# A two-layer decoder on eight cores: attention scores from split halves on four row tiles, without placed stacks

## The chip, the cores and the metric

The kernel runs on one Trainium2 chip as the same program on all 8 cores. Each core computes one of the 8 sequences (256 tokens of 512 features) by itself; the cores share only the memory that the weights come from. The metric is the device time of the slowest core in microseconds. A profile is one execution of one core, taken by the hardware profiler.

## The reference

Six blocks in a row, each added to x after a layer norm of x: attention 0 (causal, 16 heads of 32), a feature attention against a context, an fp8 MLP with a tanh GELU (2048 hidden), attention 1 (not causal, other weights), a head attention against the same context, and a mixture of experts (8 routed, 2 picked, and a shared one). The two attentions are where the change is:

```python
q, k, v = (hidden @ Wq + bq, hidden @ Wk + bk, hidden @ Wv + bv)     # per head: 256 x 32
scores = einsum('bhqd,bhkd->bhqk', q, k) / sqrt(32)                  # attention 0: causal mask
probs = softmax(scores, axis=-1)
out = einsum('bhqk,bhkd->bhqd', probs, v) ... @ Wo + bo
```

fp32 accuracy is reached with bf16 matmuls: a number is split into an upper bf16 half and a lower one, and a product is the sum of three (upper by upper, upper by lower, lower by upper).

## The kernel before

**Order of work.** No scheduler runs on the chip. `PLANS` (from line 101) holds for each phase (attn0, feature, mlp, attn1, head, experts) a list of items for PE, ACT and DVE; Pool has one list for the whole program. Each engine takes its items strictly in order and waits at each on semaphores. SyncE (`load_sync`, L468) issues all DMAs in order, also waiting in order.

**Weights.** Weights arrive as fp32 in three staging slots (`stage`, slot n % 3), each load in two halves. Loads 0 to 3 are the q, k, v and output weights of attention 0, loads 4 to 11 the MLP's, 12 to 15 the four of attention 1, and from 16 the experts'. An item `Lnnh` converts half h of load nn: ACT writes the upper halves (L443), DVE (L454) or Pool (L465) the lower ones; the MLP's become fp8 in one step. A slot may be loaded again only when the load before it is converted: `load(n)` waits for load n-3, for half after half if both have the same size, and for both halves before its first if they differ (as load 16 does from load 13). ACT's item `L16h` waits for load 16 to land (`wait_landed`, L410).

**Pool's list** holds constants, the norm's power step (`N`), lower halves, the selection matrix (`S`, three long instructions, L567 to L572), the lower half of the context (`C`), the bias addition (`B`) and `y3`, a hold: Pool waits there until both normalised tiles of attention 1 are ready.

**Attention** takes the 16 heads as four groups g of four heads r. Items: `T` transposes the normalised tiles and splits them. `Pwg` projects (w=0: q, w=1: k) 128 columns, 12 matmuls of 256 columns (L721); ACT adds the bias and writes the upper half (L843), DVE the lower (L897), both into `split`. `Vk` projects values (DVE adds their bias, L903). `Zwgk` places: matmuls with a 0/1 matrix `place` (L695) write for each head the three 32-row slices (upper, upper, lower for q; upper, lower, upper for k) above each other, so that one matmul over 96 rows gives all three products of a score; ACT or DVE copies the stack to SBUF. `Sgk` computes scores of two heads into two banks (L751, mask L754), DVE takes the row maxima of each (L917 to L921) and negates and splits them (L927, L930). `Rgk` transposes the maxima to rows (L765), ACT copies them into rows 96 and 97 of the q stack (L853), against rows of ones in the k stack; so `Bgpk`, the transposed scores (L779), come out with the maximum subtracted. ACT takes the exponentials (L862), `Wgk` sums values and denominators on four column tiles (L799), `Qg` divides (DVE: a reciprocal, L939, and a product, L941), `Cg` splits the heads (ACT L868, DVE L945), `Og` projects the output (L812), and `A` adds it to x (L951). The PSUM banks: two for S, two for B, one for sums, one for the maxima, two for T, P, V and Z.

`keep_warm` (`H`, L620) and `warm_in_chain` (`k`) issue filler matmuls on the identity. In the MLP, DVE's `f` copies half a gate tile out of PSUM (L1206), `p` and `t` are the polynomial, ACT's `q`, `h`, `a` are square, tanh and fp8 rounding (L1187).

## Time and profile before

| | |
|---|---|
| median of 3 timed runs | 373.91 us (373.74 to 398.42) |
| the profiled execution | 370.26 us |
| its span, first to last instruction, slowest core | 368.5 us (cores: 361.4 to 368.5) |
| busy: PE, DVE, ACT, Pool | 323.4, 245.1, 191.6, 85.8 us |
| chain that ended last, by engine | PE 64%, DVE 17%, DMA 7%, ACT 6%, POOL 3% |

Times in rows are us from the span's start. A row of a timeline is: start, duration, engine, line, operation, output<-inputs, shape, count of merged instructions, and in brackets how long the engine had stood idle before and what ended the wait. The duration of a merged PE row includes the pipeline of its last matmul, so the pace of matmuls is read from start to start of following rows. A row of the chain of waits is: start, length, engine, tile and line, count. A row of the table of stretches is: stretch, its length, then busy time of PE, weight loads, DVE, ACT and POOL (with counts), TensorE's granted clock, the DMA engines' busy share, and GB/s. The stages are, by the chain: attention 0 to about 79 us, the feature attention to 98, the MLP to 132, attention 1 to 192, the head attention to 246, the experts to the end.

### The profile page before, as it was taken

Reading aid. Unit: us, or ns where it says so; the run is one execution under the profiler, and the core shown is the slowest. Engines: PE = TensorE matmul, PEld = TensorE weight load, DVE = VectorE, ACT = ScalarE, POOL = GpSimd, SP = SyncE. Lnnn points to the kernel's source line nnn. Section 1 sums busy time; section 2 is a strip of 40 time slices with the busy share of each in tenths; the row PEclk is TensorE's granted clock in tenths of the full one; section 3 lists DMA queues with packets and bytes.
Section 4 is the critical chain, followed back from the end, with each engine's and each line's share of the span. In section 5 each row is a group of like instructions: output and inputs, shape, how many; then the busy total and the mean of one; then the engine's idle time right before and its main releaser. Section 6 shows DMA issues by size and latency. Waiting matters only on the chain.

```text
span 368.5 us, 6827 instructions; the slowest of 8 cores (361.4 to 368.5 us)
## 1 busy us (share of the span) xinstructions
PE 323.4 (88%) x2752; PEld 215.6 (59%) x2752; DVE 245.1 (66%) x438; ACT 191.6 (52%) x292; POOL 85.8 (23%) x72
## 2 busy tenths in 40 slices
...
GB/s 145 340 221 311 270 293 325 144 191 313 128 152 2 1 2 103 304 116 2 3 2 0 0 3 68 167 197 85 2 2 158 186 130 213 279 235 2 0 2 57
DMA packets 10847, 47.48 MB, mean 129 GB/s; under 512 B 1584, under 2 KB 1584, under 8 KB 10816
## 3 DMA queue, kind: packets, MB, share of 16 engines
...
q14 instruction: 9, 0.07, 0.1%
HBM read 45.64 MB, written 0.52 MB: 125 GB/s over the span
## 4 chain that ended last, share of the span: by engine, by line
PE 64%; DVE 17%; DMA 7%; ACT 6%; POOL 3%; issue 2%; SPq 1%; ACTq 0%; DVEq 0%; POOLq 0%
PE bank L1545 20%; PE bank L1558 10%; PE bank L695 5%; DMA sb_stage<-mlp_w 4%; PE bank L1338 4%; PE bank L624 3%; PE bank L799 3%; DMA sb_stage<-attn_w 3%; PE bank L721 3%; POOL sb_wreg L465 2%; PE bank L1333 2%; PE bank L1031 2%; PE bank L779 2%; DVE sb_negmax L927 2%; PE bank L812 1%
## 5 line engine op out<-in xcount | busy, mean ns | idle before, releaser
L465 POOL TENSOR_TENSOR sb_wreg<-sb_stage,sb_wreg 128x1024 bf16<-128x1024 f32 (+1 forms) x14 | 33.8, 2428 | 95.1 <-ACT sb_wreg L443 93.7
L443 ACT CAST sb_wreg<-sb_stage 128x1024 bf16<-128x1024 f32 (+1 forms) x28 | 33.6, 1228 | 23.8 <-DMA sb_stage<-attn_w 14.7
L1545 PE MATMUL bank<-sb_yhi_reg,sb_freg 128*128 128x256 bf16 x256 | 44.9, 273 | 0.7 <-DVE sb_ylo_reg L1618 0.7
L1545 PE MATMUL bank<-sb_ylo_reg,sb_freg 128*128 128x256 bf16 x128 | 34.9, 273 | 0.0
L1545 PE MATMUL bank<-sb_yhi_reg,sb_wreg 128*128 128x256 bf16 x192 | 33.8, 273 | 0.0
L602 POOL TENSOR_TENSOR sb_rstd<-sb_var,sb_neghalf 128x1 f32<-128x1 f32 x12 | 8.2, 680 | 107.6 <-DVE sb_var L590 107.6
L721 PE MATMUL bank<-sb_yhi_reg,sb_wreg 128*128 128x256 bf16 x128 | 24.2, 283 | 9.3 <-DVE sb_ylo_reg L892 8.4
L624 PE MATMUL bank<-sb_ident 128*128 128x128 bf16 x456 | 28.4, 222 | 3.2 <-DVE sb_bn L586 3.2
L624 PEld LDWEIGHTS bank<-sb_ident 128*128 128x128 bf16 x456 | 26.8, 99 | 5.4 <-DVE sb_bn L586 4.0
L1545 PEld LDWEIGHTS bank<-sb_yhi_reg,sb_freg 128*128 128x128 bf16 x256 | 25.0, 98 | 4.3 <-DVE sb_ylo_reg L1618 0.9
L1545 PE MATMUL bank<-sb_ylo_reg,sb_wreg 128*128 128x256 bf16 x96 | 26.2, 273 | 0.0
L465 POOL TENSOR_TENSOR sb_freg<-sb_stage,sb_freg 128x1536 bf16<-128x1536 f32 x6 | 19.9, 3332 | 22.1 <-ACT sb_freg L443 22.1
L443 ACT CAST sb_freg<-sb_stage 128x1536 bf16<-128x1536 f32 x16 | 23.0, 1471 | 2.0 <-DMA sb_stage<-moe_w 1.8
L695 PE MATMUL bank<-sb_split,sb_place 128*96 128x256 bf16 x128 | 19.9, 286 | 4.4 <-DVE sb_split L897 3.3
L454 DVE TENSOR_TENSOR sb_freg<-sb_stage,sb_freg 128x1536 bf16<-128x1536 f32 x10 | 17.5, 1756 | 8.6 <-ACT sb_freg L443 8.6
L454 DVE TENSOR_TENSOR sb_wreg<-sb_stage,sb_wreg 128x1536 bf16<-128x1536 f32 (+1 forms) x14 | 22.3, 1605 | 0.5 <-ACT sb_wreg L443 0.4
L1600 ACT CAST sb_work<-sb_work 128x256 bf16<-128x256 f32 x28 | 11.1, 402 | 22.1 <-DVE sb_work L1674 19.1
L1594 ACT ACTIVATE sb_work<-bank 128x256 f32<-128x256 f32 x28 | 10.6, 381 | 22.7 <-PE bank L1545 22.7
L1416 DVE TENSOR_REDUCE sb_rowmax<-bank 128x1 f32<-128x512 f32 x32 | 20.2, 681 | 2.4 <-PE bank L1311 2.0
L1558 PE MATMUL bank<-sb_freg,sb_work 128*128 128x512 bf16 x96 | 21.7, 380 | 0.0
L862 ACT ACTIVATE sb_work<-bank 128x512 f32<-128x512 f32 (+1 forms) x32 | 16.4, 542 | 9.4 <-PE bank L782 4.5
L1545 PEld LDWEIGHTS bank<-sb_yhi_reg,sb_wreg 128*128 128x128 bf16 x192 | 18.8, 98 | 3.0
...
## 6 DMA issues: line engine op xcount, KB each, us to landing
...
sb_bias_v<-attn_bv SPq DMA_DIRECT2D x1, 512.0 KB, 11.7
sb_bias_o<-attn_bo SPq DMA_DIRECT2D x1, 512.0 KB, 13.4
...
```

The costliest lines, as they stand in the source:

```text
L443: nc.scalar.copy(there[0], whole).then_inc(s.hi[n], 1)
L454: nc.vector.tensor_tensor(there[1], whole, there[0], ALU.subtract).then_inc(s.lo[n % SLOTS][part], 1)
L465: nc.gpsimd.tensor_tensor(there[1], whole, there[0], ALU.subtract).then_inc(s.lo[n % SLOTS][part], 1)
L624: nc.tensor.matmul(bank[:, 0:P], m.ident16[:, :], m.ident16[:, :], start=True, stop=True)
L695: ins = nc.tensor.matmul(out, stat, mov, start=(n == 0), stop=(n == len(terms) - 1))
L721: ins = nc.tensor.matmul(bank[:, 0:S], stat, mov, start=(c == 0 and n == 0), stop=(c == KC - 1 and n == 2))
L862: nc.scalar.activation(a.prob[:, g % 2, k, 2 * pair:2 * pair + 2, q0:S], a.B[k][:, :].rearrange("p (j n) -> p j n", j=2)[:, :, q0:S], ACT.Exp,
L1338: ins = nc.tensor.matmul(dst[32 * r:32 * r + 32, :], stat(r), h.prob[:, k, r, :], start=(k == 0), stop=(k == KC - 1))
L1416: nc.vector.tensor_reduce(m.rowmax[:, half, at:at + 1], h.A[n % 3][:, :], AX.X, ALU.max).then_inc(s.ha_free, 1)
L1545: ins = nc.tensor.matmul(bank[t % 2][:, 0:S], w[which][:, c, :], y[:, c, :], start=(c == 0 and k == 0), stop=(c == KC - 1 and k == 2))
L1558: ins = nc.tensor.matmul(x.O[i][:, :], hid[t % 4][:, rows], w3[w], start=(t == 0 and k == 0), stop=(t == TILES - 1 and k == 2))
L1600: nc.scalar.copy(x.h_hi[t % 4], x.hid[t % 4]).then_inc(s.hid_hi, 1)
```

## The change

The score products are made without the stacks. A head's q and k lie on 32 partitions of `split`, so each of the three terms is a matmul over 32 rows, and four heads sit on four row tiles, each with a bank of its own. The items are regrouped: `Sg` and `Bg` are now the whole group (24 matmuls each), a new item `Mg` subtracts the maxima by a product of ones (8 matmuls), `Rg` is one transposition per query tile, `Z` of the attentions is gone, `Eg r` (ACT) are the exponentials of a head, `Sg r` and `Mg` on DVE the maxima and their negation. Masks are one matmul per head for both diagonal blocks. The banks: X (four) serve S, P (banks 0 and 1 by w), T and V (2 and 3), sums (2), maxima rows (3) and the output; Y (four) serve B. Values leave PSUM by ACT without a bias; their bias is added when the heads are split. The q and k weights are laid out in column halves, so that groups 0 and 1 need only the first half of each load. Load order at the start, and all lists up to attention 1, are new; loads 9 to 15 are converted later than before, and Pool takes more lower halves. Head attention and experts keep their lists.

```diff
     "attn0": {
         "PE": """
+T0 T1 H H H P00 P01 P10 P11 S0 B0 P02 P12 R0 S1 M0 V0 R1 B1 M1 V1 S2 W0 P03 P13 R2 B2 M2 S3 W1 R3 B3 M3 W2 O0 O1
+W3 O2 O3
         "ACT": """
+T0 T1 L000 P00 L010 P01 L001 P10 P11 L011 L020 P02 L021 P12 R0 E00 E01 E02 E03 L030 V0 R1 E10 E11 E12 E13 L031 V1
+L040 P03 P13 c0 R2 E20 E21 E22 E23 L050 C0 c1 R3 E30 E31 E32 E33 C1 L060 L080 C2 C3
         "DVE": """
+Y0 Y1 T0 T1 L000 P00 L010 P01 P10 P11 S00 S01 S02 S03 M0 P02 P12 S10 S11 S12 S13 M1 L041 L051 S20 S21 S22 S23 M2
+P03 P13 Q0 L061 S30 S31 S32 S33 M3 L070 L071 C0 Q1 C1 L081 Q2 C2 Q3 C3 A0 N0 A1 N1
     "feature": {
         "ACT": """
-y0 y1 L120 L121 e0 e1 e2 e3 L130 L131 L140 L141
+y0 y1 L090 L100 L110 e0 e1 e2 e3
         "DVE": """
-Y0 Y1 y0 y1 m0 m1 d0 m2 d1 m3 d2 d3 L130 L131 A0 N0 A1 N1
+Y0 Y1 y0 y1 L091 L101 L111 m0 m1 d0 m2 d1 m3 d2 d3 A0 N0 A1 N1
     "mlp": {
         "ACT": """
-T0 T1 f00 f01 q0 f10 f11 q1 h0 f20 f21 q2 h1 f30 f31 q3 a0 h2 a1 h3 a2 a3 O0 O1 L160 L161 L150 L151
+T0 T1 f00 f01 L120 q0 L121 f10 f11 q1 h0 f20 f21 q2 h1 L130 f30 f31 q3 a0 L131 h2 a1 h3 L140 a2 L141 a3 O0 O1 L150
+L151 L160 L161
         "DVE": """
-Y0 Y1 f00 f01 f10 p00 p01 f11 ...
+Y0 Y1 f00 f01 L120 f10 L121 p00 p01 f11 ...
     "attn1": {
         "PE": """
+H H k0 k1 H k2 T0 T1 H P00 P10 P01 S0 B0 P11 R0 S1 M0 V0 R1 B1 M1 P02 V1 P12 S2 W0 R2 B2 M2 P03 P13 S3 W1 R3 B3
+M3 O0 W2 O1 W3 O2 O3
         "ACT": """
+T0 T1 P00 P10 P01 P11 R0 E00 E01 E02 E03 V0 R1 E10 E11 E12 E13 P02 V1 P12 R2 E20 E21 E22 E23 C0 P03 P13 R3 C1 E30
+E31 E32 E33 C2 C3 L180
         "DVE": """
+Y0 Y1 T0 T1 P00 P10 P01 S00 S01 S02 S03 M0 P11 S10 S11 S12 S13 M1 P02 P12 S20 S21 S22 S23 M2 Q0 C0 P03 P13 S30 S31
+S32 S33 M3 Q1 C1 w Q2 C2 Q3 C3 A0 N0 A1 N1
     "program": {
         "Pool": """
-I M N0 L010 L011 K L020 L021 B0 C0 C1 S N1 y1 L120 L121 N2 N3 y3 L140 L141 L150 L151 L160 L161 B1 N4 y4 L180 L181
+I M K N0 y0 L001 L011 L020 L021 L030 L031 B0 C0 Z S C1 N1 N2 N3 y3 L130 L131 L140 L141 L150 L151 B1 L160 L161 N4 y4
...
-    for n in range(SLOTS):
-        load(n)
-    sp.dma_start(m.bias_qk[:, :, :], dram["attn_bqk"]).then_inc(s.bias_in, 16)
-    sp.dma_start(m.bias_v[:, :, :], dram["attn_bv"].partition_broadcast(P)).then_inc(s.bias_in, 16)
+    load(0, [0])
+    sp.dma_start(m.bias_qkv[:, :, :], dram["attn_bqkv"]).then_inc(s.bias_qkv_in, 16)
+    load(1, [0])
+    for n in range(2):
+        load(n, [1])
+    load(2)
...
+    def scores(g):
+        item = f"S{g}"
+        for w in range(2):
+            wait_fill(f"P{w}{g}")
+        for r in range(G):
+            wait_taken(item, r)
+            wait_reduced(item, r)
+        wait_divided(item)
+        wait_row_taken(item)
+        q, k = a.parts
+        for qc in range(NT):
+            at = a.of_queries(qc)
+            for n, (x, y) in enumerate(three(q[0], q[1], k[0], k[1])):
+                for r in range(G):
+                    ins = nc.tensor.matmul(a.X[r][:, at], x[heads[r], g, qc * P:(qc + 1) * P],
+                                           y[heads[r], g, 0:at.stop - at.start], start=(qc == 0 and n == 0),
+                                           stop=(qc == NT - 1 and n == 2 and not a.causal))
+                    if qc == NT - 1 and n == 2 and not a.causal:
+                        ins.then_inc(s.a_full, 1)
+        if a.causal:
+            if g == 0:
+                pe.wait_ge(s.constants, MASKS)
+            for r in range(G):
+                nc.tensor.matmul(a.diagonal(a.X[r]), m.ident16[:, :], m.mask_qk[:, :, :], start=False, stop=True)\
+                  .then_inc(s.a_full, 1)
...
+    def subtract_maxima(g):
...
+        pe.wait_ge(s.negrow_ready, base + g + 1)
+        for kt in range(NT):
+            at, q0 = a.of_keys(kt), a.first_query(kt)
+            for r in range(G):
+                ins = nc.tensor.matmul(a.Y[r][:, at], m.ones16[heads[r], :], m.negrow[heads[r], g % 2, q0:S], start=False,
+                                       stop=(kt == NT - 1))
+                if kt == NT - 1:
+                    ins.then_inc(s.b_full, 1)
...
+            half, cols = g // 2, slice(g % 2 * P, (g % 2 + 1) * P)
+            if g % 2 == 0:
+                pe.wait_ge(*converted(s, a.weights + w, half))
```

`wait_taken(item, bank)` waits until the fills issued into that bank are split or copied out, `wait_reduced` until the maxima of the scores in it are taken, `wait_divided` until the sums issued so far (bank 2) are divided, `wait_row_taken` until the maxima rows (bank 3) are copied out. `values(g)` waits for `wait_reduced` of bank 2, `wait_divided` and all four exponentials.

## Rows read from the trace of the kernel before

**Rows 1.** Table of stretches: first projection, attention 0, attention 1.
```profile
17.30:20.00 2.70, 2.63 (x13) 1.92 (x14) 2.62 (x2) 2.56 (x3) 2.64 (x3) 0.50 0.92 334
...
17.30:78.50 61.20, 52.59 (x495) 36.15 (x496) 47.44 (x86) 37.01 (x61) 21.98 (x21) 0.92 0.88 261
140.30:192.20 51.90, 47.59 (x431) 31.10 (x432) 36.22 (x64) 22.94 (x44) 13.96 (x7) 1.00 0.30 94
```

**Rows 2.** Chain of waits: an output tile added, projections, narrow matmuls of the experts.
```profile
78.55 0.70 DVE sb_x L951
...
140.30 4.11 PE bank L721 x36
...
260.00 0.78 PE bank L1513 x32
```

**Rows 3.** PE timeline: sums on four column tiles, then the output projection.
```profile
73.76 0.40 PE L799 MATMUL bank<-sb_work 128*32 128x128 f32 x8
73.98 0.40 PE L799 MATMUL bank<-sb_work,sb_ones 128*32 128x128 f32 x8
74.31 0.61 PE L812 MATMUL bank<-sb_wreg,sb_heads_hi 128*128 128x512 bf16 x2
```

**Rows 4.** DVE timeline: maxima of two heads, their negation, a division.
```profile
173.38 1.28 DVE L921 TENSOR_REDUCE sb_rowmax<-bank 128x2 f32<-128x512 f32 x2
174.69 0.17 DVE L927 TENSOR_SCALAR sb_negmax<-sb_rowmax 128x4 bf16<-128x4 f32 x1
...
187.52 1.76 DVE L939 RECIPROCAL sb_work<-bank 128x256 f32<-128x256 f32 x1 [0.90 <-PE bank L799]
189.32 0.42 DVE L941 TENSOR_TENSOR sb_work<-bank,sb_work 128x256 f32<-128x256 f32 x1
```

**Rows 5.** ACT timeline: four exponentials of attention 1.
```profile
183.57 2.30 ACT L862 ACTIVATE sb_work<-bank 128x512 f32<-128x512 f32 x4
```

**Rows 6.** ACT timeline: the first two conversions of weights.
```profile
10.00 1.04 ACT L443 CAST sb_wreg<-sb_stage 128x1024 bf16<-128x1024 f32 x1 [7.92 <-DMA sb_stage<-attn_w]
12.98 1.04 ACT L443 CAST sb_wreg<-sb_stage 128x1024 bf16<-128x1024 f32 x1 [1.93 <-DMA sb_stage<-attn_w]
```

**Rows 7.** PE timeline: the first projection and the first score of attention 0.
```profile
17.36 0.37 PE L721 MATMUL bank<-sb_yhi_reg,sb_wreg 128*128 128x256 bf16 x1 [7.33 <-DVE sb_ylo_reg L892]
...
29.64 0.22 PE L751 MATMUL bank<-sb_kreg,sb_qreg 96*128 96x128 bf16 x1
```

**Rows 8.** Timeline of all engines around the selection matrix.
```profile
63.97 3.31 DVE L927 TENSOR_SCALAR sb_negmax<-sb_rowmax 128x4 bf16<-128x4 f32 x1
...
64.82 2.44 POOL L567 MEMSET sb_selreg<- 128x2816 bf16 x1
```

**Rows 9.** ACT timeline: a first exponential of the feature attention; two expert conversions.
```profile
89.48 0.69 ACT L1051 ACTIVATE sb_work<-bank,sb_small 128x512 f32<-128x512 f32 x1 [1.09 <-DVE sb_small L1073]
...
132.60 2.86 ACT L443 CAST sb_freg<-sb_stage 128x1536 bf16<-128x1536 f32 x2
```

**Rows 10.** DVE timeline: two lower halves of weights; a gate copy of the MLP.
```profile
95.51 2.36 DVE L454 TENSOR_TENSOR sb_wreg<-sb_stage,sb_wreg 128x1024 bf16<-128x1024 f32 x2 [0.38 <-ACT sb_wreg L443]
...
110.53 0.69 DVE L1206 CAST sb_work<-bank 128x512 bf16<-128x512 f32 x1 [1.05 <-PE bank L1142]
```

**Rows 11.** ACT timeline: the last two fp8 roundings of the MLP.
```profile
127.03 1.06 ACT L1187 ACTIVATE sb_heads_lo<-sb_work 128x1024 fp8e4<-128x1024 bf16 x1 [0.27 <-DVE sb_work L1233]
128.81 1.06 ACT L1187 ACTIVATE sb_heads_lo<-sb_work 128x1024 fp8e4<-128x1024 bf16 x1 [0.73 <-DVE sb_work L1233]
```

**Rows 12.** POOL timeline, four lower halves after the hold y3.
```profile
137.34 8.37 POOL L465 TENSOR_TENSOR sb_wreg<-sb_stage,sb_wreg 128x1024 bf16<-128x1024 f32 x4 [0.66 <-DVE sb_y L595]
```

**Rows 13.** ACT timeline: the two transposed tiles of attention 1 are copied.
```profile
138.14 1.07 ACT L838 CAST sb_yhi_reg<-bank 128x512 bf16<-128x512 f32 x2 [0.78 <-PE bank L641]
```

**Rows 14.** SyncE timeline: the four DMAs of loads 16 and 17.
```profile
97.95 44.48 SPq L482 DMA_DIRECT2D sb_stage<-moe_w  x4
```

**Rows 15.** Table of stretches, the last us in which load 16 moves.
```profile
104.00:105.00 1.00, 1.00 (x16) 0.82 (x13) 0.00 (x0) 1.00 (x2) 0.00 (x0) 1.00 1.01 416
```

More of the change, by code:

```diff
@@ L686, in attention_tensor, with three @@
     base = a.units
+    heads = [slice(HD * r, HD * r + HD) for r in range(G)]
+    def three(hi_a, lo_a, hi_b, lo_b):
+        return (hi_a, hi_b), (hi_a, lo_b), (lo_a, hi_b)
     def wait_fill(item):
@@ L786, in values @@
[L786 to L800 removed]
+            rows_i = slice(at[0] * P, (at[0] + 1) * P)
@@ new lines, in values @@
+    def values(g):
+        if g == 0:
+            for k in range(NT):
+                wait_fill(f"V{k}")
+        wait_reduced(f"W{g}", 2)
+        wait_divided(f"W{g}")
+        pe.wait_ge(s.exp_done, (base + g + 1) * G)
+        for k in range(NT):
+            at, q0 = a.of_keys(k), a.first_query(k)
+            for dst, is_num in ((a.num, True), (a.den, False)):
+                for r in range(G):
+                    h = (g * G + r) * HD
+                    stat = a.vals[:, k, h:h + HD] if is_num else m.ones[:, :]
+                    ins = nc.tensor.matmul(dst[heads[r], q0:S], stat, a.prob[:, g % 2, r, at],
+                                           start=(k == 0 and is_num), stop=(k == NT - 1 and not is_num))
@@ new lines, in take_values, with rows, exponentials @@
+    def take_values(k):
+        f = Fill(layer, f"V{k}")
+        act.wait_ge(s.f_full, f.full)
+        nc.scalar.copy(a.vals[:, k, :], a.X[f.bank][:, :]).then_inc(s.f_free[f.bank], 1)
+    def rows(g):
+        act.wait_ge(s.mrow_full, base + g + 1)
+        nc.scalar.copy(m.negrow[:, g % 2, :], a.mrow).then_inc(s.negrow_ready, 1)
+    def exponentials(g, r):
+        if g >= 2:
+            act.wait_ge(s.pv_done, base + g - 1)
+        act.wait_ge(s.b_full, (base + g) * G + r + 1)
+        nc.scalar.activation(a.prob[:, g % 2, r, 0:a.width], a.Y[r][:, 0:a.width], ACT.Exp, scale=a.scale)\
+          .then_inc(s.exp_done, 1)
@@ L866, in upper_heads @@
     def upper_heads(g):
         act.wait_ge(s.heads_ready, base + g + 1)
-        nc.scalar.copy(m.heads_hi[:, g, :], a.heads[:, g % 2, :]).then_inc(s.heads_upper, 1)
-    steps = {"R": rows, "B": exponentials, "C": upper_heads}
+        nc.scalar.activation(m.heads_hi[:, g, :], a.heads[:, g % 2, :], ACT.Identity,
+                             bias=m.bias_qkv[:, layer, 2 * KC + g:2 * KC + g + 1]).then_inc(s.heads_upper, 1)
+    steps = {"R": rows, "E": exponentials, "C": upper_heads, "V": take_values}
```

393 lines of the change are left out of this document (185 added, 208 removed).

## The prediction

> **What bounds the kernel now.** I read the profiled execution's stages first. The two attention stages take 61.2 and 51.9 us, and PE is busy in 52.6 and 47.6 of them [rows 1]; DVE, with 47.4 and 36.2, is not far behind. Then the chain of waits, for the pace of matmuls: 36 of 256 columns take 4.11 us of chain, of which the last one's pipeline is about 0.2, so 107 ns each [rows 2]. Then the timelines of ACT, Pool and SyncE between the MLP and attention 1, since the change moves conversions there. What the reader is to see: both attention stages are PE-bound on average, but each step also passes maxima, transposition, exponentials and division, and ACT, DVE, Pool and SyncE each work strictly in order, so one late load stops everything behind it.
>
> **PE work removed.** Placement is 16 matmuls of 256 columns per group, 16 x 0.107 = 1.7 us; their stacks cost 4 copies on ACT or DVE. Row transpositions fall from 8 to 2. Score products were 8 matmuls of 96 or 98 rows plus masks in each direction, 0.86 us in attention 1.
>
> **PE work added.** Each direction is now 24 matmuls of 32 rows. The kernel before has no row tiles, so their pace is bounded. Below: matmuls of 8 columns with a full 128-column weight load follow each other in 0.78 us / 32 = 24 ns [rows 2], so 24 of them need at least 0.59 us. Above: without any overlap 107 ns each, 2.57 us in attention 1. The nearest row is the sums on four column tiles: 8 matmuls of 128 columns from 73.76 to 73.98, 27.5 ns each [rows 3]. I take 27.5: 0.66 us, with four double masks 1.1 us in attention 0; the maxima product, 8 matmuls, 0.22 us. Between a tiled and a full matmul the row shows 74.31 - 73.98 - 8 x 0.0275 = 0.11 us [rows 3]; I count half of some four to six such changes per group on the path, +1.2 us in attention 0 and +0.8 in attention 1 (between 0 and twice that). The Trainium skill, "TensorEngine Tiling (Array Packing)", section Tiling Modes, Key Properties, speaks against the change here: changing the tiling mode drains the engine; the 0.11 us row agrees. The skill's "TensorE: Matmul & The Clock Gate", Part 3, gives 3.07 times for four row tiles of 512 columns; by that a group of four 256-column matmuls would be an estimated 0.14 us instead of 0.11, some +1.3 us for each attention stage.
>
> **Attention 0, walked.** The first projection waited until 17.36, because ACT took three conversions ahead of the transposed tiles. Now the tiles go first, and P00 needs only half a load: landed at 10.0, upper half 1.04 [rows 6], lower half 1.2 (half of 2.36) [rows 10], so P00 starts at 12.4. L010 waits for ACT behind P00; P10 starts at 16.75, P11 at 19.3, and S0, after P11 is split, at 21.9, against 29.6 before [rows 7]: 7.7 us earlier. But the banks now tie the groups together: S(g+1) needs all four X banks. S0 ends 23.0; four maxima take some 2.3 us, the negation 0.4 [rows 4] plus 1.2 behind Pool's conversions; P12 must be split; R0 is copied by ACT at 28.0, S1 starts at 28.2. Then V0 waits for S1's maxima, V1 for the rows, ACT takes V1 after E1 and L031: S2 at 39.2. W0 waits for the third maximum, then P03, P13, and S3 for Q0: 49.6. M3 and L070 meet Pool's selection matrix: before, a 0.17 us negation took 3.31 there, while Pool's 2.44 us memset ran [rows 8], and I let them lose 3 in all, about what that row lost. Q1 ends at 62.6, W2, O0, O1, Q2 (reciprocal and product, 2.2 [rows 4]), W3 at 66.7, Q3 70.4, C3, O3: the first output tile is added at 72.2, with the mode changes 73.4, against 78.55 [rows 2]. So **-5.1 us** (bounds: -10 if Pool costs nothing and the half steps hide; -1 if the lead is eaten).
>
> SyncE: one 512 KB transfer less, and the small bias ahead of the others. Loads 9 to 11 are issued at some 65 us (after L060, L070, L080), 4.7 MB, which at 300 to 400 GB/s land by 79 to 82.
>
> **Feature attention.** Three 1.43 us conversions on ACT (4.4 us) stand ahead of the first exponential, three on DVE ahead of the first maximum. The cover is PE's scores: before, two conversions of 1.04 us stood there, and ACT still waited 1.09 us, for DVE, until 89.48 [rows 9]. The loads land just in time; I take 0, and up to +4 if the cover is gone. L130 and L131 leave the end of DVE's list, where they were hidden.
>
> **MLP.** L120 and L121 are new on both engines ahead of DVE's continuous polynomial. DVE had 1.05 us of waiting before the copy at 110.53 [rows 10]; with 1.2 us each, the second after ACT's L121, the polynomial starts 2.6 us later, and it runs without gaps to the end. L140 and L141 stand before a2 and a3 on ACT, which waited only 0.27 and 0.73 us [rows 11]: two times 1.04 less about 1.0 makes +1.1. **+3.7 us** (bounds +1 and +5).
>
> **The late load: the largest term.** ACT's last MLP items are L160 and L161; behind them in its queue stand T0 and T1 of attention 1, and behind those every projection. L160 waits for load 16 to land. SyncE issues it only when both halves of load 13 are converted (slot 16 % 3 = 13 % 3, sizes differ). Before, load 13 was converted in the feature attention, and load 16 went out at 97.95 [rows 14]. Now its lower halves are Pool's, behind the hold y3, that is, not before attention 1's tiles are normalised: 137.34 in the time of before, at which Pool starts there now too [rows 12]. Two of its conversions are 8.37 / 2 = 4.2 us. The very same pair held load 17 before: SyncE's four DMAs end at 97.95 + 44.48 = 142.4 [rows 14]. Load 16 took from 97.95 until 105.0 to land, the last us at 416 GB/s [rows 15]: 7.05 us. The second cast ends 1.43 later [rows 9]. From 137.34: 4.2 + 0.1 + 7.05 + 1.43 = 12.8, where ACT copied T0 after 0.8 [rows 13]. **+12.0 us** (bounds +9 with the transfer undisturbed and +15 with eight cores at once). Late next are the projections: PE stands idle about 9 us there. The granted clock after 7.33 us of idleness [rows 7] was 0.50, 1.2 of 2.4 GHz, for 13 matmuls in 2.7 us [rows 1], 1.3 lost: **+1.4 us** (0 to 3).
>
> **Attention 1, walked** from P00: P10 1.3, P01 2.6, split at 5.1, S0 5.2, four maxima (0.64 each, half of 1.28 [rows 4]) until 8.65, negation 9.05, R0 copied 9.95, S1 10.0; V0 waits for S1's third maximum, 12.9; R1, B1, M1 16.9, P02, V1, P12; S2 23.4 after P12's split; W0 26.2; P03, P13; S3 33.5; W1 36.4, R3, B3, M3 39.2, O0; Q1 40.6, only then C1 and E3 on ACT (2.3 us [rows 5]); W2 40.6, O1, Q2 44.8, W3, O2, Q3 49.0, C3, O3; first tile added at 50.8, +0.8 for mode changes, against 51.9 [rows 1]. So **-0.3 us** (-5 to +4): the removed PE work becomes waiting on maxima and divisions. Pool's B1 and L16 are through before M0.
>
> **Sum**: -5.1 + 0 + 3.7 + 12.0 + 1.4 - 0.3 = +11.7 us. Head and experts keep their lists and waits: their loads follow Pool as before. The profiled execution took 370.26, so 382.0; the median of the runs shown is 3.65 above it, so **385.5 us**.
>
> **Rivals.**
> - *The lead is kept.* If attention 0 keeps the 7.7 us of its first scores and both stages shrink by the placement's 4 x 1.7 = 6.8 us besides, the sum is -7.7 - 6.8 - 6.8 + 3.7 + 12.0 + 1.4 = -4.2: 369.7. For it: PE's busy share before [rows 1]. Against: after S0, S1 waits for DVE and ACT, not PE. It decides if S(g+1) is not held by the maxima and the splits. This one ends not slower. 0.16.
> - *The late load hurts nobody*: if load 16 had landed before the tiles are transposed, terms 12.0 and 1.4 fall away, -1.7: 372.2. Against: the order of Pool's items. 0.07.
> - *Row tiles don't overlap* (the change doesn't do what it says): +1.9 us on each of seven products on attention 1's path, +1.3 on attention 0's, +0.6 for each M: 13.4 + 9.1 + 5 = 27.5 more, 413. Against: the column tiles' pace [rows 3]. 0.06.
> - *The clock falls inside the attentions.* PE now has waits of 2 us between short bursts, with some 35 us of work in 51; if half of it ran at the lower level, attention 1 alone gains 8 us: 394. For it: the mean clock of 0.92 in attention 0 before [rows 1]. 0.11.
> - Forecast 0.60.
>
> About 2% (7.5 us) is what a measurement of this kernel tells from no change: the bounds are 366.4 and 381.4. The forecast's terms leave about one in seven of it under 381.4, so slower 0.52 + 0.06 + 0.11 + 0.02 = 0.71, same 0.24, faster 0.05 (out of the first rival). The range leaves out the serial case and the lower half of the first two rivals: 373 to 396.
>
> **What would show it.** SyncE's two DMAs of load 16 directly after Pool's second conversion behind y3, and ACT idle on that load for about 10 us before it casts; T0's copy 12 us after the tile is ready; PE at clock 0.5 after it. First score of attention 0 near 22 and first output tile near 73; 24 score matmuls of a group in 0.7 us, at 27 ns; attention 1 from first projection to first tile still near 52. The prediction falls if load 16 lands early, if S(g+1) follows S(g) within 5 us throughout, or if row tiles run at 107 ns.

## The result, and the profile after

The changed kernel is slower: 396.3 us median of 4 runs (390.47 to 402.18), against 373.83 us for the kernel before, timed beside it. Some executions of every program on eight cores run with one die at a lower clock, here the two longest of the four (400.41 and 402.18 us); they are left out of the ratios, and the ratio is **1.051**, with a 95% interval of 1.044 to 1.057, that is, 16 to 21 us. The profiled executions took 370.26 and 390.47 us, spans 368.5 and 388.8: +20.3 us, which is what the rows below are read against. The forecast was +11.7 and 385.5 us, in a range of 373 to 396: the two runs that the ratio uses (390.47 and 392.19) lie inside it, the median of all four 0.3 above its end.

The page of the changed kernel; first busy time, then the span in 40 slices:

```profile
PE 313.8 (81%) x2870; PEld 204.8 (53%) x2888; DVE 230.9 (59%) x405; ACT 172.4 (44%) x267; POOL 90.3 (23%) x72
...
PE   3678664889985960868766979989999999999996
...
PEclk9998886889999895789889899999999999999999
...
PE 60%; DVE 15%; ACT 8%; issue 7%; DMA 6%; POOL 2%; SPq 0%; DVEq 0%; ACTq 0%; POOLq 0%
```

PE has 9.6 us less work than before and DVE 14.2, in a span that is 20 us longer: the change removed work and added waiting. "issue" has 7% of the chain, 2% before; its longest pieces (5.68, 2.16 and 2.11 us) are PE ahead of sums and values, where a wait for several semaphores has no releaser in the trace.

To see in which stage the time went, I take DVE's first statistics of a stage as its end, and in attention 1 also ACT's copy of the first transposed tile (T0). All times are us of the slowest core of each profiled execution; the row of the changed kernel is the one to explain, the others belong to the experiments below.

| kernel | attention 0 ends | feature | MLP | to T0's copy | T0's copy to end of attention 1 | rest |
|---|---|---|---|---|---|---|
| before | 79.27 | 19.52 | 34.20 | 5.15 | 54.80 | 175.6 |
| changed | 80.96 | 18.85 | 37.35 | 16.25 | 62.24 | 173.2 |
| e_act_later | 79.61 | 22.45 | 37.35 | 5.15 | 63.03 | 173.1 |
| e_pool_early | 81.56 | 19.97 | 40.89 | 5.15 | 66.12 | 173.1 |
| e_late_in_before | 80.06 | 19.06 | 34.20 | 19.29 | 55.15 | 175.9 |
| e_conv_back | 81.01 | 18.85 | 35.44 | 5.15 | 64.99 | 173.1 |
| f_warm | 78.47 | 22.61 | 37.36 | 5.15 | 57.35 | 175.7 |
| f_bank2 | 77.18 | 22.76 | 37.36 | 5.15 | 58.91 | 173.0 |
| f_sel | 73.66 | 25.62 | 37.36 | 5.15 | 62.90 | 173.1 |
| f_serial | 81.85 | 19.11 | 37.36 | 5.14 | 63.43 | 173.1 |
| g_placed | 80.83 | 19.45 | 37.36 | 5.14 | 57.20 | 173.2 |
| g_placed_conv | 80.75 | 19.47 | 36.28 | 5.15 | 54.21 | 173.1 |
| g_placed_warm | 80.96 | 18.66 | 36.47 | 5.15 | 54.28 | 173.2 |
| h_best | 73.62 | 19.67 | 36.27 | 5.15 | 56.90 | 173.1 |

So the +20.3 are +1.7, -0.7, +3.2, +11.1, +7.4 and -2.4. The table compares one core with one core, and the eight cores of one execution differ. Attention 0 ended at 75.54 to 80.76 on the cores of the kernel before and at 77.28 to 80.96 on those of the changed one; the medians are 78.7 and 79.0, so most of the 1.7 comes from which core was the slowest. By the medians of all eight cores the terms are +0.3, +0.3, +3.2, +11.3, +6.4 and -1.7. A difference of 1 or 2 us in the column of attention 0, or of 3 in a single feature stage, is therefore not read as an effect of an edit below.

One large term is the wait ahead of T0. The answers to [rows 12 to 14], ACT's, SyncE's and POOL's timelines:

```profile
150.23 1.47 ACT L445 CAST sb_freg<-sb_stage 128x1536 bf16<-128x1536 f32 x1 [11.45 <-DMA sb_stage<-moe_w]
152.03 1.47 ACT L445 CAST sb_freg<-sb_stage 128x1536 bf16<-128x1536 f32 x1 [0.33 <-DMA sb_stage<-moe_w]
153.41 1.06 ACT L922 CAST sb_yhi_reg<-bank 128x512 bf16<-128x512 f32 x2
```
```profile
145.79 4.96 SPq L484 DMA_DIRECT2D sb_stage<-moe_w  x4
```
```profile
141.51 12.52 POOL L467 TENSOR_TENSOR sb_wreg<-sb_stage,sb_wreg 128x1024 bf16<-128x1024 f32 x6 [0.66 <-DVE sb_y L602]
153.99 2.49 POOL L1050 TENSOR_TENSOR sb_x<-sb_x,sb_bias_o 128x512 f32<-128x512 f32 x2
156.43 6.15 POOL L467 TENSOR_TENSOR sb_freg<-sb_stage,sb_freg 128x1536 bf16<-128x1536 f32 x2
```

Read from the bottom: POOL begins load 13's lower halves at 141.51, 4.2 us later SyncE issues load 16, ACT waits 11.45 us for it, casts twice, and only then copies T0, 11.9 us after POOL's start where it was 0.8 before [rows 12, 13].

The products on row tiles (those of attention 0 are half of 128 columns, half of 256), attention 0 and attention 1 (PE's timeline; pace from start to start):

```profile
22.18 0.68 PE L816 MATMUL bank<-sb_split 32*128 32x128 bf16 x24 [1.39 <-DVE sb_split L978]
22.79 0.61 PE L825 MATMUL bank<-sb_mask_qk,sb_ident 128*128 128x256 bf16 x4
...
163.35 0.84 PE L816 MATMUL bank<-sb_split 32*128 32x256 bf16 x24 [1.24 <-DVE sb_split L978]
164.00 0.84 PE L848 MATMUL bank<-sb_split 32*128 32x256 bf16 x24
```

24 matmuls take 0.61 and 0.65 us, 25 and 27 ns each: the row tiles do what the change wants of them. The granted clock in the attentions is the other large thing. A table of stretches of the changed kernel (length, busy PE, PEld, DVE, ACT, POOL, then the clock; 0.50 is 1.2 of 2.4 GHz), four short stretches and attention 1 as a whole:

```profile
56.40:61.50 5.10, 5.05 (x62) 2.67 (x62) 4.83 (x6) 0.37 (x1) 4.96 (x3) 0.50 0.83 292
...
155.50:160.50 5.00, 4.94 (x24) 3.44 (x25) 0.48 (x1) 0.47 (x1) 5.00 (x3) 0.50 1.00 325
171.70:173.70 2.00, 1.94 (x5) 0.76 (x5) 0.56 (x3) 0.00 (x0) 0.00 (x0) 0.50 0.00 0
...
198.20:201.70 3.50, 3.41 (x32) 1.38 (x32) 1.01 (x4) 0.00 (x0) 0.00 (x0) 0.52 0.03 5
...
155.50:214.90 59.40, 43.54 (x499) 25.74 (x504) 26.08 (x46) 16.12 (x34) 7.08 (x3) 0.87 0.20 70
```

The clock was 1.00 throughout attention 1 before [rows 1]; now it is 0.87, and 0.86 to 0.90 from T0's copy on over the eight cores.

### The profile page after: what moved, and what is told of

It is laid out like the page before. It is cut to its first block, busy times and chain, and to the rows that moved or that the text cites. A ratio compares the mean times of both kernels' runs of the same rounds, so it can differ in the third digit from the quotient of the medians.

```text
span 388.8 us, 7038 instructions; the slowest of 8 cores (382.3 to 388.8 us)
## 1 busy us (share of the span) xinstructions
PE 313.8 (81%) x2870; PEld 204.8 (53%) x2888; DVE 230.9 (59%) x405; ACT 172.4 (44%) x267; POOL 90.3 (23%) x72
## 4 chain that ended last, share of the span: by engine, by line
PE 60%; DVE 15%; ACT 8%; issue 7%; DMA 6%; POOL 2%; SPq 0%; DVEq 0%; ACTq 0%; POOLq 0%
PE bank L1622 19%; PE bank L1635 9%; PE bank L881 5%; PE bank L790 5%; PE bank L1415 3%; PE bank L631 3%; DMA sb_stage<-mlp_w 3%; PE bank L896 2%; DMA sb_stage<-attn_w 2%; POOL sb_wreg L467 2%; PE bank L798 2%; PE bank L1107 2%; DVE sb_rowmax L1493 2%; PE bank L1410 2%; DMA sb_stage<-moe_w 2%
## 5 line engine op out<-in xcount | busy, mean ns | idle before, releaser
L467 POOL TENSOR_TENSOR sb_wreg<-sb_stage,sb_wreg 128x1024 bf16<-128x1024 f32 (+1 forms) x16 | 38.0, 2393 | 106.8 <-ACT sb_wreg L445 105.5
L790 PE MATMUL bank<-sb_yhi_reg,sb_wreg 128*128 128x256 bf16 x128 | 25.6, 293 | 16.3 <-DVE sb_ylo_reg L974 12.2
L1622 PE MATMUL bank<-sb_yhi_reg,sb_wreg 128*128 128x256 bf16 x192 | 33.8, 273 | 0.0
L631 PE MATMUL bank<-sb_ident 128*128 128x128 bf16 x480 | 31.8, 230 | 1.8 <-DVE sb_bn L593 1.8
L631 PEld LDWEIGHTS bank<-sb_ident 128*128 128x128 bf16 x480 | 30.7, 104 | 4.1 <-DVE sb_bn L593 2.3
L467 POOL TENSOR_TENSOR sb_freg<-sb_stage,sb_freg 128x1536 bf16<-128x1536 f32 x6 | 19.9, 3338 | 20.3 <-ACT sb_freg L445 20.3
L790 PEld LDWEIGHTS bank<-sb_yhi_reg,sb_wreg 128*128 128x128 bf16 x128 | 13.4, 105 | 21.2 <-issue 15.9
L881 PE MATMUL bank<-sb_work 128*32 128x256 f32 (+1 forms) x128 | 12.4, 464 | 14.7 <-issue 8.8
L978 DVE SCALAR_TENSOR_TENSOR sb_split<-bank,sb_bias_qkv,sb_split 128x256 bf16<-128x256 f32 x16 | 7.6, 482 | 26.2 <-ACT sb_split L927 26.2
L1677 ACT CAST sb_work<-sb_work 128x256 bf16<-128x256 f32 x28 | 11.1, 403 | 23.1 <-DVE sb_work L1751 20.1
L1635 PE MATMUL bank<-sb_freg,sb_work 128*128 128x512 bf16 x92 | 20.8, 379 | 0.2
L927 ACT ACTIVATE sb_split<-bank,sb_bias_qkv 128x256 bf16<-128x256 f32 x16 | 7.6, 477 | 29.4 <-PE bank L790 29.4
## 6 DMA issues: line engine op xcount, KB each, us to landing
sb_context<-ctx SPq DMA_DIRECT2D x1, 512.0 KB, 14.4
```

The source lines that it names most:

```text
L467: nc.gpsimd.tensor_tensor(there[1], whole, there[0], ALU.subtract).then_inc(s.lo[n % SLOTS][part], 1)
L631: nc.tensor.matmul(bank[:, 0:P], m.ident16[:, :], m.ident16[:, :], start=True, stop=True)
L790: ins = nc.tensor.matmul(bank[:, 0:S], stat, mov, start=(c == 0 and n == 0), stop=(c == KC - 1 and n == 2))
L881: ins = nc.tensor.matmul(dst[heads[r], q0:S], stat, a.prob[:, g % 2, r, at], start=(k == 0 and is_num), stop=(k == NT - 1 and not is_num))
L1622: ins = nc.tensor.matmul(bank[t % 2][:, 0:S], w[which][:, c, :], y[:, c, :], start=(c == 0 and k == 0), stop=(c == KC - 1 and k == 2))
L1635: ins = nc.tensor.matmul(x.O[i][:, :], hid[t % 4][:, rows], w3[w], start=(t == 0 and k == 0), stop=(t == TILES - 1 and k == 2))
```

## The experiments

### The late load: one wait, four kernels

**e_act_later.** ACT's two casts of load 16 are moved behind the projections:

```
 mlp ACT:   ... a3 O0 O1 L150 L151 [- L160 L161]
 attn1 ACT: ... P02 V1 P12 [+ L160] R2 E20 E21 E22 E23 C0 P03 P13 [+ L161] R3 C1 ...
```

> ACT's two conversions of load 16 leave the end of its MLP list and stand in attention 1 instead, one before the third group's row copy, one before the fourth's; everything else is the changed kernel. Late-load theory: T0 of attention 1 is copied about 1 us after its tile is ready, 11 us earlier than in the changed kernel, and the time falls by 9 to 12 us, to about 379 to 382. Rival (the wait on load 16 only hides another wait that then shows, or attention 1 pays it back): less than 3 us gained. Clock theory besides: PE's granted clock in the first projection stays near full, since PE is no longer idle for 12 us, another 1 to 2 us.

Measured: 382.28 us median, ratio to the kernel before 1.024 (1.016 to 1.032), against 1.051 for the changed kernel: about 10 us gained (0.0264 of 373). ACT's timeline of it:

```profile
139.02 2.01 ACT L445 CAST sb_wreg<-sb_stage 128x1024 bf16<-128x1024 f32 x2
144.56 1.07 ACT L922 CAST sb_yhi_reg<-bank 128x512 bf16<-128x512 f32 x2 [3.53 <-PE bank L648]
```

The cast of the late load is gone from between these two, and the stretch up to T0's copy is 5.15 us, to the hundredth what it was before. That is the 11.1 us. The first projection ran at clock 1.00 in 4.10 us, so the slow start went with the wait. The feature stage took 22.45 instead of 18.85 on this core, where load 11 landed late, at 90.1; the other seven cores have 18.66 to 19.50.

**e_late_in_before.** The same fault, put alone into the kernel before:

```
 feature DVE: ... m3 d2 d3 [- L130 L131] A0 N0 ...
 Pool:        ... N2 N3 y3 [+ L130 L131] L140 L141 ...
```

> The kernel before with one thing of the change: the lower halves of load 13 taken from the end of DVE's feature list and given to POOL behind the hold y3. Late-load theory: the kernel before becomes slower by what the changed kernel loses there, 10 to 13 us (about 384 to 387), with ACT waiting on load 16 ahead of T0 of attention 1. Rival (the wait matters only together with the new attention): under 3 us.

Measured: 386.68 us, ratio 1.039 (1.036 to 1.042), so +14.4 us. Its ACT timeline:

```profile
147.50 1.47 ACT L443 CAST sb_freg<-sb_stage 128x1536 bf16<-128x1536 f32 x1 [14.45 <-DMA sb_stage<-moe_w]
149.34 1.47 ACT L443 CAST sb_freg<-sb_stage 128x1536 bf16<-128x1536 f32 x1 [0.36 <-DMA sb_stage<-moe_w]
150.72 1.99 ACT L443 CAST sb_wreg<-sb_stage 128x1024 bf16<-128x1024 f32 x2
152.61 1.06 ACT L838 CAST sb_yhi_reg<-bank 128x512 bf16<-128x512 f32 x2
```

14.1 us more ahead of T0's copy (12.9 to 14.9 over the cores). It is more than the 11 of the changed kernel and a little over what was expected, since the kernel before has two further casts (L150, L151, 1.99 us) behind load 16 in ACT's queue. The rest of attention 1 is as before (55.15). With both kernels the wait is shown, not only argued: it comes from the place of two POOL instructions.

**e_pool_early and e_conv_back.** Two ways to let load 16 go out earlier:

```
 e_pool_early, Pool:     ... N1 N2 [+ L130 L131] N3 y3 [- L130 L131] L140 ...
 e_conv_back, Pool:      ... N1 [+ L120 L121] N2 [+ L130 L131] N3 y3 [- L130 L131] L140 ...
            feature ACT: ... e2 e3 [+ L120 L121 L130 L131 L140 L141]
            mlp ACT and DVE: the same items removed; ACT's L160 L161 ahead of L150 L151
```

> POOL's lower halves of load 13 stand before the statistics N3 and the hold y3 instead of behind them, so load 16 can be issued as soon as ACT has cast L130 and L131 in the MLP. Late-load theory: SyncE issues load 16 near 128, it lands before the MLP ends, and the same 9 to 12 us are gained as by moving ACT's casts. If POOL's two 4 us subtractions slow DVE's polynomial beside them, 1 to 4 us of it go to a longer MLP stage. Rival (the load is late for another reason, such as SyncE's own queue): load 16 still issued behind 140 and no gain.

> The changed kernel with the conversions of the MLP put back where the kernel before had them: ACT's L120 to L141 behind the last exponential of the feature attention, the lower halves of loads 12 and 13 on POOL ahead of its statistics N2 (those of load 12 from DVE, those of 13 from behind the hold). This takes both terms together: MLP stage 3 us shorter (about 34 from 37), late load 11 us gone. Expected 14 to 15 us less than the changed kernel, about 376 to 378. Rival (the moved casts make the MLP start late): half of that or less, with the MLP's first gate copy behind ACT.

Measured: 389.57 us (ratio 1.045, 1.040 to 1.050) and 382.02 us (1.028, 1.022 to 1.034). Both are misses. The first gained 2 us by the ratios instead of 9 to 12, which the intervals do not tell from nothing; the second 8.4 instead of 14 to 15. Both have the 5.15 us ahead of T0's copy, so the late load is gone in both; but attention 1 is 3.9 and 2.8 us longer than in the changed kernel, and in e_pool_early the MLP is 3.5 us longer. What came instead is in e_pool_early's timelines of POOL and of DVE:

```profile
155.12 2.48 POOL L1050 TENSOR_TENSOR sb_x<-sb_x,sb_bias_o 128x512 f32<-128x512 f32 x2
157.56 6.13 POOL L467 TENSOR_TENSOR sb_freg<-sb_stage,sb_freg 128x1536 bf16<-128x1536 f32 x2
```
```profile
156.51 1.88 DVE L990 TENSOR_REDUCE sb_rowmax<-bank 128x2 f32<-128x512 f32 x3
158.62 2.07 DVE L1004 TENSOR_SCALAR sb_negpad<-sb_rowmax 128x8 bf16<-128x8 f32 x1 [0.23 <-DVE sb_rowmax L990]
160.72 3.02 DVE L1006 SCALAR_TENSOR_TENSOR sb_negpad<-sb_rowmax,sb_negpad 128x8 bf16<-128x8 f32 x1
163.64 0.47 DVE L978 SCALAR_TENSOR_TENSOR sb_split<-bank,sb_bias_qkv,sb_split 128x256 bf16<-128x256 f32 x1
```

The negation of 8 columns, 0.18 and 0.19 us elsewhere, takes 2.07 and 3.02 (the same within 0.01 on all eight cores, and in e_conv_back), and each part ends where one of POOL's 3.06 us subtractions ends; the maxima beside POOL, which read PSUM, keep 0.63 us each. The split from PSUM keeps its 0.48 beside POOL too, as in the changed kernel's attention 0:

```profile
27.38 2.12 POOL L467 TENSOR_TENSOR sb_wreg<-sb_stage,sb_wreg 128x1024 bf16<-128x1024 f32 x1 [0.86 <-ACT sb_wreg L445]
27.72 0.48 DVE L978 SCALAR_TENSOR_TENSOR sb_split<-bank,sb_bias_qkv,sb_split 128x256 bf16<-128x256 f32 x1 [0.56 <-ACT sb_split L927]
```

In the changed kernel the late load had kept POOL's work away from this negation. Removing one wait uncovered another of 4.7 us. The Trainium skill's page "SBUF — State Buffer", section Who interferes with whom, states the rule: a DVE instruction in a two-port mode, or one with two SBUF inputs while GpSimd reads SBUF, and a GpSimd instruction exclude each other for the whole instruction. By that rule, the trace agrees: the first negation is of the one kind, the second has two SBUF inputs, and the operations from PSUM are free. e_act_later loses less here because it keeps POOL's lower halves of load 16 out of this place; its negation took 0.74 and 1.20. Its time is no better than e_conv_back's (382.28 and 382.02), since it keeps the longer MLP stage.

### Attention 0 and 1: banks, clock, POOL's constants, row tiles

These four start from e_act_later.

**f_warm.** Matmuls that compute nothing in PE's waits of both attentions, for example

```
 attn1 PE: H H k0 k1 H k2 T0 T1 H P00 P10 P01 [+ h023] S0 B0 P11 [+ h125] R0 S1 M0 [+ h206] V0 R1 ...
 h<n><bank><count>: 4 * count matmuls of 128 columns into X[bank], once its reader is done
```

> On the kernel in which ACT converts load 16 later (382.3 us): idle matmuls of 128 columns (55 ns each) put into PE's waits of both attentions, 8 to 28 at a time (twice 36 ahead of the third sums of attention 0), each into a bank whose reader is done. They compute nothing. Clock theory: TensorE's granted clock falls in the attentions because PE waits 1.5 to 2.5 us between short bursts; with the waits filled it stays near 1.00, each set of sums takes 1.75 us in attention 1 and 1.31 in attention 0 instead of 2.8 to 3.6, and each attention is 3 to 6 us shorter: 370 to 376. Rival (power: the clock falls for the work itself, not for the waits): clock as low as before or lower, and the fillers cost their own time, 383 to 390.

Measured: 378.98 us, ratio 1.019 (1.012 to 1.025): 3.3 us less than e_act_later by the medians, 2.1 by the ratios, whose intervals overlap. It is less than expected, and the gain is read from the stages. Tables of stretches, first e_act_later's attention 1, then f_warm's and the start of its experts:

```profile
146.70:206.80 60.10, 43.14 (x498) 25.13 (x503) 27.54 (x46) 18.80 (x36) 18.24 (x9) 0.86 0.33 107
```
```profile
145.70:200.00 54.30, 46.35 (x662) 32.57 (x663) 27.56 (x46) 18.78 (x36) 18.28 (x9) 1.00 0.39 119
...
240.00:247.00 7.00, 5.92 (x28) 1.11 (x24) 3.36 (x7) 4.50 (x9) 0.65 (x2) 0.76 0.83 291
```

Attention 1 ran at 1.00 and was 5.7 us shorter than on e_act_later's slowest core with 0.86: the price of the low clock there. Between the medians of the eight cores it is 3.2 us (60.5 to 57.4), since five of e_act_later's cores had 0.91 and 60.4 to 60.5 us. Attention 0 gained 1.1, within what its cores differ by; DVE held its third sums (f_sel, below). The stages behind gave back 2.6 us on this core. They did so with the clock at 0.76 in a stretch where e_act_later has 1.00; the kernel before has 0.76 there too. On three cores of f_warm, and on three of the kernel before, these stages took 173.1 us as in the changed kernel.

**f_bank2.** DVE takes bank 2's maximum first:

```
 DVE, all eight groups:  S00 S01 S02 S03  ->  S02 S03 S00 S01
```

> On the same kernel: DVE takes the maxima of heads 2 and 3 of each group ahead of those of heads 0 and 1, in both attentions. PE's values and sums write bank 2, which until now is released by the third maximum. Bank theory: V0, W0 and W1 start 1.3 us earlier after their scores (waits of about 2.0 us become 0.7), in six places, of which some is taken back by DVE's chain to the next group; 2 to 6 us gained, plus what the clock gives back: 375 to 380. Rival (the maxima chain through the negation bounds the step, and PE's earlier start only lengthens its next wait): within 1.5 us of 382.3.

Measured: 374.60 us, ratio 1.005 (1.001 to 1.009): 7.7 us gained, the upper end of the expectation. In PE's timeline of f_bank2, the sums W0 and W1 of attention 1:

```profile
174.52 1.08 PE L881 MATMUL bank<-sb_work 128*32 128x256 f32 x8 [0.98 <-issue]
...
185.09 0.64 PE L881 MATMUL bank<-sb_work 128*32 128x256 f32 x8 [0.82 <-DVE sb_rowmax L990]
```

The waits ahead of them were 2.11 and 1.96 us in e_act_later. So "issue" there was the third maximum, and the tie through the shared banks is worth 4.1 us in attention 1 and 2.4 in attention 0 (3.9 and 2.4 between the medians of the cores).

**f_sel.** POOL's constants leave the middle of attention 0:

```
 Pool: ... B0 C0 [- Z S] C1 N1 [+ Z S] N2 ...
```

> On the same kernel: POOL makes the placement constants and the selection matrix (Z and S) behind the first statistics of the feature stage instead of in the middle of attention 0. Blocking theory: DVE's operations between SBUF tiles wait while POOL works on its large tiles; without them L070 and L071 take 0.95 us each instead of 6.5 for both, and C0 0.5 instead of 1.4: attention 0 is 3 to 6 us shorter (bn of its first tile near 75 instead of 79.6). The same POOL work then stands in the feature stage, where up to 2 us can come back. Rival (DVE was not on the path there, W2 waits for something else): no change in attention 0.

Measured: 380.64 us, ratio 1.020 (1.016 to 1.025), only 1.6 us less, which the intervals do not tell from nothing, but attention 0 ended at 73.66, where seven kernels with the old place have 77 to 82, and at 71.76 to 74.16 over its eight cores. DVE's timelines of the changed kernel and of f_sel:

```profile
57.58 6.50 DVE L459 CAST sb_freg<-sb_stage 128x1536 fp8e4<-128x1536 f32 x2
64.00 1.37 DVE L1020 SCALAR_TENSOR_TENSOR sb_heads_lo<-sb_work,sb_bias_qkv,sb_heads_hi 128x256 bf16<-128x256 f32 x1
```
```profile
56.78 1.82 DVE L459 CAST sb_freg<-sb_stage 128x1536 fp8e4<-128x1536 f32 x2
58.51 0.48 DVE L1020 SCALAR_TENSOR_TENSOR sb_heads_lo<-sb_work,sb_bias_qkv,sb_heads_hi 128x256 bf16<-128x256 f32 x1
...
79.65 4.24 DVE L459 CAST sb_freg<-sb_stage 128x1536 fp8e4<-128x1536 f32 x2
84.48 2.60 DVE L459 CAST sb_freg<-sb_stage 128x1536 fp8e4<-128x1536 f32 x1 [0.60 <-DMA sb_stage<-mlp_w]
```

The two casts lose 4.7 us beside POOL's selection matrix, and the lower heads 0.9 beside the lower half of the context, which is POOL's next item: 5.6 in all. Moved, the constants meet the feature stage's three casts instead (4.24 and 2.60 us for what takes 1.82 and 0.96), and that stage gave back 3.2 us of the 6.0 on the slowest core; between the medians of the eight cores it gave back 5.9 of 7.8.

**f_serial.** The loop over heads outside the loop over terms, so that three matmuls on one row tile follow each other:

```
-for n, (x, y) in enumerate(three(...)):
-    for r in range(G):
+for r in range(G):
+    for n, (x, y) in enumerate(three(...)):
```

> On the same kernel: in the score products of both directions the loop over the four heads (row tiles) stands outside the loop over the three terms, so three matmuls of one row tile follow each other before the next tile's. If consecutive matmuls overlap only across row tiles, the 24 matmuls of a product take up to three times as long in attention 1 (2.0 instead of 0.65 us), 8 products, of which 5 or so are on the path: 3 to 8 us slower. If the pace of 27 ns comes from something that does not depend on the neighbour's tile: no change, within 1 us.

Measured: 382.12 us, ratio 1.022 (1.016 to 1.028), no change, and the pace of the product is the same:

```profile
150.96 0.86 PE L816 MATMUL bank<-sb_split 32*128 32x256 bf16 x24 [1.24 <-DVE sb_split L978]
151.61 0.86 PE L848 MATMUL bank<-sb_split 32*128 32x256 bf16 x24
```

Neighbours need not be on different row tiles for the 27 ns. Longer series on one tile were not tried.

### Putting the cures together

**g_placed, g_placed_conv, g_placed_warm.** From e_act_later with f_bank2:

```
 Pool:      I M K N0 y0 [+ Z] L001 [+ s] L011 L020 L021 [+ u] L030 [+ v] L031 B0 C0 [- Z S] C1 ...
            (s, u, v: memset and two selections of the matrix)
 attn0 ACT: ... L050 C0 c1 [+ L060] R3 E30 E31 E32 E33 [+ L080] C1 [- L060 L080] C2 C3
 attn0 DVE: ... M3 L070 L071 [+ L081] C0 Q1 C1 [- L081] Q2 ...
 g_placed_conv: and ACT's, DVE's and Pool's L12 and L13 as in e_conv_back, ACT's L14 too
 g_placed_warm: and fillers in the waits that are left
```

> Three placements together on the kernel with ACT's later load 16: the maxima of bank 2 first (374.6 us alone); POOL's placement and selection constants spread over its own waits of attention 0 (behind L001, L021 and L030), where DVE has no operation between SBUF tiles except the second group's negation; ACT's L060 and L080 and DVE's L081 earlier, so that loads 9 and 11 are issued 10 us earlier. Theory: attention 0 shorter by 4 to 6 us (no 2.5 us negation, no 5.1 us pair of casts), the feature stage back at 19 us because load 11 has landed: 366 to 370, faster than the kernel before. Rival (each gain only uncovers the next wait, as the feature stage did when the constants moved): 372 to 375.

> The same, with the MLP's conversions moved out as before (ACT's L120 to L141 behind the last exponential of the feature attention, lower halves of loads 12 and 13 on POOL ahead of N2). Theory: another 2 us less than the kernel with the three placements, 364 to 368, and no 5 us negation in attention 1 this time, since POOL starts fewer conversions behind the hold and load 16's come late. Rival (POOL's four lower halves stall DVE's normalisation at the start of the MLP): 0 to 2 us more instead.

> The last kernel with idle matmuls in the waits that are left (ahead of the scores that wait for a split, of the third and fourth sums and of the last output product). Clock theory: attentions at a granted clock near 1.00, 2 to 4 us less there; but the stages behind them give back some 2.5 us, as they did with fillers before (clock 0.76 in the seven us at the start of the experts, where the kernels with a low clock in attention 1 had 1.00). Net 0 to 2 us less than without the fillers. Rival (fillers only cost): 1 to 3 us more.

Measured: 374.20 us (1.003, 1.000 to 1.006), 371.21 (0.994, 0.992 to 0.997) and 371.11 (0.994, 0.991 to 0.996). The first missed: attention 0 ended at 80.83 as if nothing had been moved. DVE's timeline of g_placed:

```profile
57.53 0.96 DVE L459 CAST sb_freg<-sb_stage 128x1536 fp8e4<-128x1536 f32 x1 [0.29 <-DMA sb_stage<-mlp_w]
63.70 0.96 DVE L459 CAST sb_freg<-sb_stage 128x1536 fp8e4<-128x1536 f32 x1 [5.21 <-DMA sb_stage<-mlp_w]
64.58 0.48 DVE L1030 SCALAR_TENSOR_TENSOR sb_heads_lo<-sb_work,sb_bias_qkv,sb_heads_hi 128x256 bf16<-128x256 f32 x1
```

The casts no longer wait for POOL, but L081, moved ahead of C0, now waits 5.21 us for load 8, with C0 and Q1 behind it: the same kind of fault as the change's, made by me. g_placed_conv gained its further 3 us, though not the 364 to 368 expected. The fillers gained nothing clear of noise. On the slowest core g_placed_conv has clock 1.00 in attention 1 without them, though PE still waits up to 2.1 us there; its other cores have 0.96 to 1.00 and 54.1 to 55.2 us, so at most 0.9 us was left to gain.

**h_best.** One item put back: `... M3 L070 L071 C0 Q1 C1 L081 Q2 ...`

> The kernel with the placements and the conversions moved out (371.2 us), with DVE's conversion L081 back behind C1, where the changed kernel has it. In the three kernels with it ahead of C0, DVE stood idle 4.4 to 5.2 us for load 8 to land, with the second group's division Q1 behind it, and attention 0 gained nothing from the constants. Theory: that wait goes, Q1 starts at 60 to 61 instead of 65, the first tile of attention 0 is added 4 us earlier (its statistics near 76.5 instead of 80.8), and the time is 366 to 368. Rival (load 11 then lands too late for the feature stage and takes it back): 370 to 371, with the feature stage 22 us long instead of 19.5.

Measured: **365.03 us** (363.45 to 367.11, 6 runs), ratio 0.980 (0.976 to 0.984): 2% faster than the kernel before and 7% faster than the changed one. DVE's timeline:

```profile
57.01 1.82 DVE L458 CAST sb_freg<-sb_stage 128x1536 fp8e4<-128x1536 f32 x2
58.75 0.48 DVE L1029 SCALAR_TENSOR_TENSOR sb_heads_lo<-sb_work,sb_bias_qkv,sb_heads_hi 128x256 bf16<-128x256 f32 x1
59.14 1.75 DVE L1023 RECIPROCAL sb_work<-bank 128x256 f32<-128x256 f32 x1
```

Q1 starts at 59.14 where g_placed had 64.97, attention 0 ends at 73.62, and the feature stage keeps 19.67. On all eight cores attention 0 ends between 70.97 and 73.62; in g_placed_conv it was 75.70 to 80.75.

## Why the prediction was right, and where it was not

The direction and the largest term were right; three terms were mis-sized, and two of them cost 13 us between them, so the sum of +11.7 us was 8.6 too small. The time is inside the range because its upper end takes in the rival of the clock (394 us), and part of that rival came true.

- **PE work.** Row tiles were taken at 27.5 ns a matmul; measured 25 and 27. The rival "no overlap" is out, and so is the dearer pace that the prediction estimates beside it (0.14 us for four matmuls of 256 columns): 24 in 0.65 us are 0.11 us for four. Mode changes are small enough that the walk of attention 0 held to the first scores: 22.18 against 21.9, S1 at 28.62 against 28.2.
- **Attention 0, the first failed step: -5.1 forecast, +1.7 measured** (+0.3 between the medians of the cores). The lead at the first scores was there (29.64 before, 22.18 now) and was lost in three pieces.
  - Up to the fourth group's scores the trace falls 4.2 us behind the walk (53.79 against 49.6). The walk has no term for what stands there: V0 and W0 run at half the clock, some 1.3 and 1.4 us more, and the third group's maxima start 0.9 us late behind a cast of DVE that waits for its load until 40.16 and then takes 2.54 us instead of 0.96 beside POOL. The maxima of the fourth group start 0.93 us after its scores, those of the third 1.86.
  - From there to the third sums (67.59 against 62.6) only 0.8 is added. The loss to POOL's selection matrix was entered as 3 us, and DVE's rows show 5.6 for the matrix and the context behind it.
  - From the third sums to the first tile 3.0 are added: the third full set of sums took 2.8 us at 0.50 (the first two 2.7), where the fourth took 1.3 at full clock, and the clock of the stretch from 67.5 to 72 was 0.51.

```profile
31.70:34.50 2.80, 2.79 (x7) 1.02 (x7) 0.43 (x3) 1.01 (x2) 1.72 (x1) 0.53 0.94 292
44.50:47.30 2.80, 2.76 (x33) 1.68 (x34) 2.40 (x3) 0.00 (x0) 2.34 (x2) 0.51 0.95 266
```
```profile
40.16 2.54 DVE L459 CAST sb_freg<-sb_stage 128x1536 fp8e4<-128x1536 f32 x1 [3.74 <-DMA sb_stage<-mlp_w]
42.62 0.28 DVE L987 TENSOR_REDUCE sb_rowmax<-bank 128x1 f32<-128x128 f32 x1
```
```profile
40.76 0.68 PE L816 MATMUL bank<-sb_split 32*128 32x128 bf16 x24 [0.98 <-ACT sb_work L933]
53.79 0.68 PE L816 MATMUL bank<-sb_split 32*128 32x128 bf16 x24 [1.71 <-DVE sb_work L1016]
```

Without POOL's matrix, f_sel ends attention 0 6.0 us earlier (7.8 between medians), somewhat more than the 5.6 of the rows. How much of the clock was on the path is only bounded: f_warm's 1.1 us with DVE still in the way, and the 2.5 us by which f_sel is still later than the walk with POOL's 3 us taken out (72.9 against 70.4).
- **Feature stage: 0 forecast, -0.7 measured.** The cover held, but barely: the loads were expected by 79 to 82, and DVE's last cast had to wait for load 11 until 89.3. Where that load came later still, 3 to 4 us came, as the upper bound said. This happened on one core each of e_act_later, f_warm and f_bank2 (22.45 to 22.76), in each case the slowest core; their other cores have 18.66 to 19.56, also those on which attention 0 ended earlier. It is a matter of when a load lands on a core, and not of the lists alone.
- **MLP: +3.7 forecast, +3.2 measured.** The polynomial starts 2.2 us later behind L120 and L121 (2.6 in the walk), and has one gap of 0.32 us.
- **Late load: +12.0 forecast, +11.1 measured.** The pieces were those of the sum: POOL's start, 4.2 us, then the landing, which took 6.2 us instead of 7.05, and the cast. Two experiments show it from both sides.
- **Attention 1, the second failed step: +1.4 - 0.3 forecast, +7.4 measured.** The ramp was 2.5 instead of 1.4 (36 matmuls in 6.56 us, 4.11 before [rows 2]). From P00 the walk said 5.2 for S0 and 23.4 for S2, and the trace has 7.8 and 28.1. Most of the rest is the clock in the middle, at 0.50 to 0.65 in three stretches of 2 to 4.4 us. That was the rival given 0.11: its mechanism came true beside the forecast, with some 4 us here instead of the 8 it was priced at (1.0 in the stretch at 171.7, 1.7 at 198.2, and 1.5 at 186.6, where 4.4 us ran at 0.65: length times what the clock lacked of 1.00). f_warm puts the clock term of attention 1, without the ramp, at 5.7 us on the slowest core and at 3.2 between medians. The share of waits that could have been avoided is f_bank2's 4.1, not separate from the clock.
- **Head and experts: 0 forecast, -2.4 measured.** Not foreseen, and it goes by core: three of the eight cores of the kernel before took 173.0 to 173.2 us there, as every core of the changed kernel did, and five took 174.1 to 176.0; on four of these five the granted clock was 0.86 in the first 12 us of the experts, where the other cores have 1.00. The slowest core is one of these. The same is seen in e_late_in_before and f_warm. Why a core loses its clock there is open. It is not simply that a fast attention 1 is paid for: two cores of g_placed_conv and three of h_best had 1.00 in attention 1 and kept 173.1 to 173.2.

Of the rivals, "the lead is kept" failed as the walk said, on the banks: S(g+1) waits for maxima and splits. Open is what lowers the clock. Fillers raised it in f_warm, so the waits have a part in it, but they do not decide alone: the cores of one execution run the same lists and got different clocks in attention 1, 0.86 to 0.94 in f_sel (63.0 to 58.9 us) and 0.94 to 1.00 in h_best. h_best's slowest core had 0.94 and 56.9 us; three of its cores had 1.00 and 54.1 to 54.2, what the slowest core of g_placed_conv has.
